# Layer 0 of a two-layer transformer: dense work in three slots of four, undivided values, and VectorE adding the causal mask to the key scores in the slot with values

**Profiler page.** One profiled execution on the slowest core, in us unless ns is written; L12 is line 12 of the kernel. 1 busy time (PEld: TensorE's weight loads), 2 busy tenths in 40 slices (PEclk: granted clock), 3 DMA queues, 4 the chain that ended last, 5 costly groups with the idle time before them and its releaser, 6 DMA issues. The chain is left out here.

```text
span 1118.2 us, 25117 instructions
## 1 busy us (share of the span) xinstructions
PE 1067.5 (95%) x7605; PEld 657.8 (59%) x7606; DVE 703.3 (63%) x2445; ACT 656.7 (59%) x1339; POOL 451.2 (40%) x521
## 2 busy tenths in 40 slices
PE   6889999999999999999999699999999999999998
PEld 3465656666666656664665445555555555555566
DVE  6866665666656576663359756656555756565668
ACT  4325454545545454547544757777777777777741
POOL 4233022212222000000220057777777777777620
PEclk9999999999999999999989989999999999999999
DMA  7501030113111121102012567574647645578387
GB/s 250 114 11 33 15 53 20 33 31 54 33 33 33 34 43 22 25 2 59 26 57 66 127 146 243 168 251 132 208 159 243 190 142 189 173 230 280 105 314 293
DMA packets 81789, 129.66 MB, mean 116 GB/s; under 512 B 32884, under 2 KB 53109, under 8 KB 81142
## 3 DMA queue, kind: packets, MB, share of 16 engines
q1 hardware_dynamic: 61852, 77.13, 24.5%
q0 software_dynamic: 15360, 47.21, 13.1%
q10 hardware_dynamic: 4448, 3.72, 1.1%
HBM read 97.57 MB, written 30.05 MB: 114 GB/s over the span
## 5 line engine op out<-in xcount | busy, mean ns | idle before, releaser
L710 DVE CUSTOM_DVE_ANT_0 a_masked<-a_ps_s,a_mask 128x512 bf16<-128x512 f32 (+3 forms) x512 | 230.3, 487 | 161.9 <-PE a_ps_s L877 159.8
L623 ACT ACTIVATE a_probs<-a_ps_e 128x512 f32<-128x512 f32 (+1 forms) x384 | 188.2, 527 | 120.8 <-PE a_ps_e L898 119.4
L1930 PE MATMUL e_ps_gu<-e_w_gu,e_xT 128*64 x640 | 208.8, 470 | 2.4 <-ACT e_s_gu L1745 1.6
L1930 PE MATMUL e_ps_gu<-e_s_gu,e_xT 128*64 128x352 f32 x640 | 208.8, 470 | 0.0
L188 POOL DMA_INDIRECT yn<-rows,inv x160 | 159.1, 994 | 120.4 <-DVE inv L1456 61.1
L1706 POOL DMA_INDIRECT y<-e_y,dst x160 | 164.4, 1028 | 58.5 <-issue 28.0
L1955 PE MATMUL e_ps_y<-e_w_d,e_hT 88*64 x640 | 151.5, 379 | 0.9 <-DVE e_hT L1822 0.9
L1955 PE MATMUL e_ps_y<-e_s_d,e_hT 88*64 88x256 f32 x640 | 151.5, 379 | 0.0
L895 PE MATMUL a_ps_e<-a_qT,a_kT 75*128 75x512 bf16 (+3 forms) x512 | 140.9, 303 | 2.1 <-ACT a_probs L623 1.6
L877 PE MATMUL a_ps_s<-a_kT,a_qT 72*128 72x512 bf16 (+3 forms) x512 | 131.9, 300 | 5.3 <-DVE a_headmax L710 2.6
L1930 PEld LDWEIGHTS e_ps_gu<-e_w_gu,e_xT 128*64 128x64 f32 x640 | 81.7, 137 | 91.9 <-issue 91.0
(11 more groups left out here) (259 smaller groups left out, 1873.1 us busy)
## 6 DMA issues: line engine op xcount, KB each, us to landing
e_w_gu<-e_gu SPq DMA_DIRECT2D x64, 352.0 KB
e_w_d<-e_down SPq DMA_DIRECT2D x64, 176.0 KB
a_qT<-qk_parts SPq DMA_DIRECT2D x45, 192.0 KB
e_w_gu<-y SPq DMA_DIRECT2D x8, 768.0 KB
qk_parts<-a_stage SPq DMA_DIRECT2D x16, 256.0 KB, 2.6
qkv<-y SPq DMA_DIRECT2D x12, 256.0 KB
e_w_d<-y SPq DMA_DIRECT2D x4, 768.0 KB
yn<-rows,inv POOLq DMA_INDIRECT x160
```

What stands on the lines that cost most here:

```text
L623: nc.scalar.activation(probs[:, i % HKV, UCOL[u]:UCOL[u + 1]], ps_e[:, (i * 3 + u) % 2, 0:w], ACT.Exp, scale=SCALE0).then_inc(exp_done, 1)
L710: ins = V.tensor_tensor_reduce(masked[:, n % 2, c:c + w], ps_s[:, n % 2, c:c + w], mask[:, T - w:T], 1.0, -3e38, ALU.add, ALU.max, headmax ...
L1930: ins = nc.tensor.matmul(ps_gu[r * SEG:(r + 1) * SEG, j % 2, 0:2 * INTER1], xT[:, j // 2 % 2, j % 2, k * P + r * SEG:k * P + (r + 1) * SEG ...
```

**Old kernel.**

| | before |
| --- | --- |
| time, median of 3 | 1124.38 us |
| profiled execution, its own time | 1120.06 us |
| its span | 1118.2 us |
| TensorE busy, whole span | 1067.5 us, 95% |
| VectorE busy, whole span | 703.3 us, 63% |
| ScalarE busy, whole span | 656.7 us, 59% |
| TensorE, VectorE, ScalarE busy from 210 to 250 us | 39.72, 26.82, 22.29 us |
| the same from 290 to 330 us | 39.73, 23.35, 18.92 us |
| granted TensorE clock from 50 to 490 us | 1.00 |
| row maxima (L710), first and last start | 43.4 and 513.6 us |
| exponentials (L623), first and last start | 81.5 and 537.9 us |
| mask matmuls (L898) | 512, 112.4 us busy |

**Task.**

```python
xn = layernorm(x)
x = x + attention0(xn, wq, wk, wv, wo) + ffn0(xn, ...)   # layer 0
xn = layernorm(x)
x = x + attention1(xn, ...) + experts(xn, ...)           # layer 1, 64 experts, top 8
```

```python
def attention0(x, wq, wk, wv, wo):     # 32 query heads, 8 key heads, head size 8
    q, k = rope(x @ wq.T), rope(x @ wk.T)
    v = x @ wv.T                       # k and v are repeated 4 times
    scores = einsum('bhtd,bhsd->bhts', q, k) / sqrt(8)
    scores = scores + triu(-inf, k=1)  # causal mask
    y = einsum('bhts,bhsd->bhtd', softmax(scores), v)
    return y @ wo.T

def ffn0(x, ...):                      # 1024 wide, with Walsh-Hadamard transforms
    x = fwht(x * SU_ug) / 64
    h = silu(x @ W_gate.T * ...) * (x @ W_up.T * ...)
    return fwht(h * SU_dp) / 64 @ W_down.T * ...
```

**Modification.** Dense work is put in three slots of every four, over two banks of its own. In the fourth slot stand the values of a whole group of four heads, in one block between the second and the third unit of key scores; the dense work comes behind the third unit and ahead of the last unit of maxima. In that slot (heads whose number is divisible by four) the mask matmuls are left out, and VectorE adds the mask in PSUM, ahead of the exponential. ScalarE takes the third exponential after its copies for the front, and those copies one slot later; the values are copied out in the slot after. Transposed values and transposed maxima move to the banks of the values and of the front. The diff is cut to its core; two lines that name the new semaphore, calls that drop an argument, and the layer's other code are left out.

```diff
@@ -199,11 +199,11 @@
     with ctx:
         HEADS = B * H0 // REP * REP
         STEPS = HEADS // HKV
-        LAG, END = 12, HEADS + 12 + 5
+        LAG, END = 12, HEADS + 12 + 3
         EARLY, OWN = TPB + 1, TPB
         FFN0 = 1
         HALF = T // 2
-        NQ, NV, NX = 3, 3, 3
+        NQ, NV, NX = 3, 3, 4
         STEPS_R, NS_ = 7, NP_ * 2 + 2
         KEYS_BY_SP, FOLDED = 1, 6
         RQ = MROW + NP_
@@ -262,26 +262,26 @@
...
-        ps_t = psum(ctx, nc, "a_ps_t", [P, TPB, P])
-        ps_f = psum(ctx, nc, "a_ps_f", [P, 512])
+        ps_f = psum(ctx, nc, "a_ps_f", [P, 2, 512])
         ps_r = psum(ctx, nc, "a_ps_r", [P, 512])
+        ps_t = ps_y[:, :].rearrange("p (a c) -> p a c", c=P)
+        ps_m = ps_r[0:HKV * TPB, 0:P]
         ps_parts = ps_r[:, :].bitcast(BF16).rearrange("p (m c) -> p m c", c=P)
-        ps_lag = ps_e[:, 1, :]
-        ps_h = (ps_f[:, :], ps_t[:, :, :].rearrange("p a c -> p (a c)"))
+        ps_h = (ps_f[:, 0, :], ps_f[:, 1, :])
 
         (id_in, const_in, mask_in, ones_in, late_in, had_in, wgu_in, wd_in, wqkv_in, scale_in, dve_step, pool_step,
          had_ready, had_copied, down_had, down_copied, w_ready, v_clear, var_ready, std_ready, rstd_ready,
          xn_dve, xn_pool, xT_ready, xT_copied, qkv_ready, qkv_copied, parts_dve, parts_pool,
          partsT_ready, staged, gu_ready, th_ready, g_ready, h_ready, down_ready, added,
          max_ready, max_done, mT_ready, neg_ready, m_rested, m_split, m_in, st_ready, exp_done, pv_done,
-         y_copied, yT_ready, den_ready, norm_done, rot_dve, rot_pool, half_ready, warm_set, pad_set) = sems(
...
@@ -299,11 +299,15 @@
         def ffn_at(s):
 
             n, c = divmod(s - FFN0, 16)
-            return (n, c) if 0 <= n < 2 * B and c < 12 else (None, None)
-
-        def dense_bank(n, i):
-
-            return ps_lag if n == 0 and i % 2 else ps_f
+            return (n, c // 4 * 3 + c % 4) if 0 <= n < 2 * B and c % 4 < 3 else (None, None)
+
+        def masked_by_dve(i):
+
+            return i % 4 == 0
+
+        def dense_bank(i):
+
+            return ps_f[:, i % 2, :]
 
         def front_at(s, c):
 
@@ -312,8 +316,10 @@
 
         def parts_at(s):
 
-            f = (s - 2) // 8 + EARLY - 1
-            return f if s % 8 == 2 and f < NT else None
+            if s == 2:
+                return EARLY - 1
+            f = (s - 6) // 8 + EARLY
+            return f if s >= 6 and s % 8 == 6 and f < NT else None
 
         def group_at(s, c):
 
@@ -392,8 +398,6 @@
             for n in range(1, NQ):
                 load_q(n)
             for n in range(STEPS + 1):
-                if n:
-                    load_maximum(n - 1)
                 if n + TPB < NT:
                     store(n + TPB)
                 m = n + 1
@@ -402,6 +406,8 @@
 
                         sp.wait_ge(stored[r], (m + TPB) // 2 * 16)
                     load_k(sp, m // TPB)
+                if n:
+                    load_maximum(n - 1)
                 if NQ <= m < STEPS:
                     load_q(m)
             late.load(sp, t, late_in)
...
                                          scale=ws_ug[:, 1, i:i + 1]).then_inc(th_ready, 1)
                     if i == NI0 - 1:
                         nc.scalar.activation(warm[:, :], ident[:, 0:1], ACT.Exp)
                     return
-                nc.scalar.activation(th[:, i % 2, :], dense_bank(n, i)[:, 0:HALF], ACT.Tanh,
+                nc.scalar.activation(th[:, i % 2, :], dense_bank(i)[:, 0:HALF], ACT.Tanh,
                                      scale=half_g[:, i:i + 1]).then_inc(th_ready, 1)
+
+            def exponential(i, u):
+                if masked_by_dve(i):
+                    act.wait_ge(masked_done, i // 4 * 3 + u + 1)
+                else:
+                    act.wait_ge(st_ready, i * 3 + u + 1)
+                w = UCOL[u + 1] - UCOL[u]
+                nc.scalar.activation(probs[:, i % HKV, UCOL[u]:UCOL[u + 1]],
+                                     ps_e[:, (i * 3 + u) % 2, 0:w],
+                                     ACT.Exp, scale=SCALE0).then_inc(exp_done, 1)
 
             act.wait_ge(half_ready, 1)
             nc.scalar.activation(warm[:, :], ident[:, 0:1], ACT.Silu)
@@ -602,7 +618,7 @@
                 n, c = ffn_at(s - 1)
                 if n is not None and c < NI0:
                     tanh(n, c)
-                y = group_at(s, 3)
+                y = group_at(s, 1)
                 if y is not None:
                     act.wait_ge(pv_done, y + 1)
                     if y:
@@ -617,21 +633,19 @@
                     elif i == 0:
 
                         act.wait_ge(w_ready, 2)
-                    for u in range(3):
-                        act.wait_ge(st_ready, i * 3 + u + 1)
-                        w = UCOL[u + 1] - UCOL[u]
-                        nc.scalar.activation(probs[:, i % HKV, UCOL[u]:UCOL[u + 1]],
-                                             ps_e[:, (i * 3 + u) % 2, 0:w],
-                                             ACT.Exp, scale=SCALE0).then_inc(exp_done, 1)
-                f = front_at(s, 1)
+                    exponential(i, 0)
+                    exponential(i, 1)
+                f = front_at(s - 1, 1)
                 if f is not None:
                     copy_xT(f)
-                f = parts_at(s)
+                f = parts_at(s - 1)
                 if f is not None:
                     copy_parts(f)
-                f = front_at(s, 3)
+                f = front_at(s - 1, 3)
                 if f is not None:
                     copy_qkv(f)
+                if 0 <= i < HEADS:
+                    exponential(i, 2)
 
         @block.vector
         def _(dve):
@@ -712,9 +726,16 @@
                                                  headmax[:, i // HKV % 2, i % HKV, q:q + 1])
                 ins.then_inc(max_done, 1)
 
+            def hide_future(i, u):
+                dve.wait_ge(st_ready, i * 3 + u + 1)
+                blocks = len(UNITS[u])
+                s3 = ps_e[:, (i * 3 + u) % 2, 0:blocks * P].rearrange("p (a c) -> p a c", c=P)
+                V.tensor_tensor(s3, s3, causal[:, :].rearrange("p (a c) -> p a c", a=1).to_broadcast([P, blocks, P]),
+                                ALU.add).then_inc(masked_done, 1)
+
             def normalize(y):
                 dve.wait_ge(yT_ready, y + 1)
-                y4 = ps_t[:, :, :].rearrange("p a (j c) -> p a j c", c=VW)
+                y4 = ps_t.rearrange("p a (j c) -> p a j c", c=VW)
                 V.reciprocal(rden[:, :, :], y4[:, :, :, HD]).then_inc(den_ready, 1)
                 dve.wait_ge(den_ready, y + 1)
                 n, G = divmod(y, 2)
...
@@ -755,18 +776,26 @@
                     if n:
 
                         dve.wait_ge(m_split, n * NP_)
-                    V.tensor_scalar(negmaxT[:, :], ps_t[0:HKV * TPB, 0, :], -1.0, None, ALU.mult)\
+                    V.tensor_scalar(negmaxT[:, :], ps_m, -1.0, None, ALU.mult)\
                      .then_inc(neg_ready, 1)
-                if s < HEADS:
-                    max_unit(s, 0)
                 n, c = ffn_at(s - 1)
                 if n is not None:
                     if c < NI0:
                         gate(n, c)
                     elif c % 2:
                         add(n, (c - NI0) // 2)
+                hide = 0 <= s - LAG < HEADS and masked_by_dve(s - LAG)
+                if hide:
+                    hide_future(s - LAG, 0)
+                if s < HEADS:
+                    max_unit(s, 0)
+                if hide:
+                    hide_future(s - LAG, 1)
                 if s < HEADS:
                     max_unit(s, 1)
+                if hide:
+                    hide_future(s - LAG, 2)
+                if s < HEADS:
                     max_unit(s, 2)
                 if FOLDED + s < 10:
                     down_piece(FOLDED + s)
@@ -786,6 +815,8 @@
 
                     if f >= 6:
                         pe.wait_ge(qkv_copied, f * 2)
+                        pe.wait_ge(neg_ready, f - EARLY)
+                        pe.wait_ge(staged, f)
                     pe.wait_ge(staged, min(f - 1, TPB))
                 ps = ps_s[:, f % 2, :] if f < EARLY else ps_r[:, :]
                 for k in range(KD):
@@ -809,9 +840,10 @@
 
             def parts_T(f):
                 pe.wait_ge(parts_dve if f in ON_DVE else parts_pool, turn(f) + 1)
-                if f >= TPB:
-
-                    pe.wait_ge(xT_copied, min(f + 2, NT))
+                if f >= EARLY:
+                    pe.wait_ge(qkv_copied, (f + 1) * 2)
+                elif f == EARLY - 1:
+                    pe.wait_ge(xT_copied, EARLY + 1)
                 if f:
                     pe.wait_ge(staged, f)
                 for m in range(NS_):
@@ -890,72 +922,57 @@
                     pe.wait_ge(exp_done, x - 1)
                 else:
                     pe.wait_ge(qkv_copied, EARLY * 2)
-                    pe.wait_ge(h_ready, NI0)
                 for a, c in UNITS[u]:
```

(100 more changed lines are left out.)

**After the run.** Change in run time: +0.52%.

The changed kernel takes 1128.74 us (median of 18 runs, 1125.68 to 1132.74) against 1122.64 us for the kernel before in 18 runs on the same chips. The ratio is 1.0052, with a 95% interval of 1.0041 to 1.0064: slower, by about 6 us. The profiled execution of the changed kernel has a span of 1128.1 us, 9.9 us more than before.

What follows compares the result with a forecast made beforehand. The prediction took TensorE to bound layer 0. Its terms, -7 - 10 - 4 + 29 + 9 + 3 - 3, gave +17 us, of which it took half, +8, for 1132 us, range 1110 to 1150.

Steps and rivals of the forecast that it cites:

- TensorE bounds layer 0, and a mask matmul costs it 0.055 us, 7 us for 128: Layer 0: TensorE is busy 39.7 of every 40 us; dropping 128 mask matmuls of 0.055 us saves 7 us.
- One block of values instead of three pieces saves 0.3 us for four heads, 10 us: Values slot: one undivided block avoids the pieces' late starts and drains, 0.3 us per four heads, 10 us for 32 groups.
- Fewer waits for the one bank of dense work, 4 us: Dense work spread over three slots in four: removes some waits on the one bank, saving 4 us.
- A wait of 0.9 us for each group behind the values: In and after the values slot: 2.2 us chain against 1.3 us of matmuls stalls TensorE 0.9 us, 29 us over 32 groups.
- 0.15 us in each of the two other slots, 9 us: Two other slots: nothing stands between second and third key unit, so TensorE waits some 0.15 us each, 9 us.
- The tail loses 3 us, the first slots give back 3: Layer 0's ends: the tail without dense work loses 3 us; first slots, lighter by three dense pieces, give back 3.
- The sum of +17 us was halved to +8: Whole kernel: terms sum to +17 us; half is taken, +8, since part of the waits replaces waits already there.
- The other side, 1108 us: ScalarE's slack hides the chain behind the copy, savings of 7, 10, 4 us stand nearly alone; faster by over 0.3%: 0.32.

**Why the kernel became slower, and the prediction came true.**

**The main cause.** Moving the mask of every fourth head from TensorE to VectorE costs about 5 us of the 6. With the mask of all heads put back on TensorE, and everything else as changed, the kernel took 1123.6 us against 1128.74, a ratio to the kernel before of 1.0011 (0.9995 to 1.0027). The mean granted clock is nearly the same in both, 0.9825 and 0.983 by the medians, so a slower clock is not what separates them. In the full loop one of the three additions per head costs: the third unit of key scores stands behind the block of values, and TensorE has only some 0.7 us of other work before it needs the exponential of that unit. With that one addition given back to TensorE, and the two others left on VectorE, the kernel took 1120.63 us. The block of values, 2.3 us long, hides the other two. With the third addition on VectorE, the way from that unit to the next head's third unit is 2.07 us and not 1.79. These 0.28 us count one of a head's four saved mask matmuls already; the other three give back 0.165 us and leave a loss of 0.115 us, 3.7 us for 32 groups. The remaining 1 to 2 us of the 5 are not split up by any run; in the profiled execution the first head, which has no block of values to hide its additions, had two waits of TensorE of 0.42 and 0.51 us, and its clock fell right after them.

**The new schedule, for its part, moved nothing on balance**, because ScalarE's order took back what it saved. With the mask on TensorE and ScalarE's copy of the values moved behind the next head's first two exponentials, the kernel took 1116.52 us, 7 us less than without that move. The kernel before took 1122.89 us beside these runs.

Step by step:

- *TensorE bounds layer 0, and a mask matmul costs it 0.055 us, 7 us for 128.* Right. The kernel with every mask on TensorE and the one with only the third unit's there differ in three such matmuls for each group of four heads, and TensorE waits alike in both: groups follow each other every 14.96 us with the three and every 14.82 us without, 0.14 us for three, a little under 3 x 0.055. The Trainium skill, "TensorE: Matmul & The Clock Gate", section "Back-to-back issue gap", states about 56 ns for an isolated 128-column matmul at full clock, which the trace's 0.055 to 0.06 us bears out. The same section states about 81 ns for a stream that loads weights ahead of each matmul; here each mask matmul has a weight load of its own and still takes the smaller figure, and so do eight bf16 pairs of 128 columns in a row elsewhere in the loop (89.91 to 90.36 us in the changed kernel, 0.056 us each), so the measurement decides.
- *One block of values instead of three pieces saves 0.3 us for four heads, 10 us.* The mechanism was right, the term too small: 2.87 us for the pieces with their gaps against 2.38 us for the block with its gap, 0.49 us, 16 us in all.
- *Fewer waits for the one bank of dense work, 4 us.* About right: TensorE's weight loads waited 6.7 us for VectorE's gate before and 2.0 us after.
- *A wait of 0.9 us for each group behind the values: addition, exponential, copy of the values, next exponential.* The links and their order were right, and 2.2 us was forecast for the chain where the trace has 2.07. Work between is 1.3 us, 1.4 where a transposition of maxima stands in it, so the waits are 0.77 or 0.66 us, about 23 us in all and not 29. No link is far off. Scores to exponential take 0.65 us where 0.70 was forecast (0.25 and 0.45); without the addition they take 0.38 us, so the hand-over to VectorE adds 0.27. Exponential to copy takes 0.28 where 0.4 was forecast, copy to the next exponential 0.48 and not 0.59, since ScalarE starts the next instruction before the end on record of the last, and from there to the scores 0.66 and not 0.55. And it is not one wait but two: the mask makes the one ahead of the second unit, 0.36 us; the copy of the values makes the one ahead of the third, 0.41 us, with the mask on either engine.
- *0.15 us in each of the two other slots, 9 us.* Right: 0.13 and 0.14 us in the two slots read.
- *The tail loses 3 us, the first slots give back 3.* The tail lost 4.8 us: about 3, and 1.7 more because its last block of values took 4.05 us where the kernel before needed 2.36, since TensorE's granted clock had fallen. The next stage lost 1.5 us in the same way. The clock was not foreseen. The first slots gave back nothing in the end. Their first exponential came 1.4 us earlier (80.1 against 81.5 us), but the dense work left out ahead of it follows within the first 16 heads, and these heads together took 4.6 us more (52.0 against 47.4), with the first head's waits and a fall of the clock right behind them. With the mask on TensorE they took 47.7 us.
- *The sum of +17 us was halved to +8, since part of the waits replaces older ones.* The reason has some support, the half was a guess. At their measured sizes the loop's terms, -7 - 16 - 5 + 23 + 9, come to +4 us for 128 heads, so +3 for the 96 heads behind the first 16. There the changed kernel was 0.9 us faster. So about 4 us of older waits went with the change, an estimate by difference; no run takes them apart.
- *+8 us forecast, 6 measured.* The sign and the size are in part luck. The forecast saw the loss in the full loop, and in the profiled executions the full loop lost nothing: nearly all of the 9.9 us of span lies in the first 16 heads (4.6), the tail (4.8) and the next stage (1.5), less 1.2 in the rest of the loop. The forecast savings were 7 us too small for the block of values and the dense bank, the forecast waits 6 us too large, and the slow clock was missing. What was right is the mechanism that the exchange itself loses by the third unit's chain.
- *The other side, 1108 us, if ScalarE's slack hides the chain behind the copy.* That slack exists but not in that order. With the copy moved behind the next head's first two exponentials, the loop lost 12.3 us and the kernel took 1120.66 us; with the mask also on TensorE, 1116.52 us.

**What to carry to other kernels.**

An operation may be moved from the bound engine to a slack one if other work of the bound engine covers the hand-over; ask this for each instance and not for the sum. Here two additions in three were free in the full loop, and the third cost more than all the matmuls saved; where the covering work was missing, in the first head, they were not free either. When the order of the bound engine changes, put the other engines' copies behind whatever it will wait for next. And look at the stages where the bound engine runs thin after a change: time saved in the full loop can go to a lower clock in the tail (the loop was 12.3 us shorter with the copy moved, the tail 6.9 us longer).

**What the runs showed that was not expected.**

TensorE's clock fell more often in layer 0 of the changed kernel than in the one before. One fall stands behind the first head's key scores, another in the tail. The first head has no block of values in its slot, so nothing hides VectorE's additions. TensorE waits for them twice, and the dense work behind runs slowly:

```profile
80.78 0.28 PE L926 MATMUL a_ps_e<-a_qT,a_kT 75*128 75x256 bf16 x1 [0.42 <-ACT a_probs L611]
...
81.68 0.39 PE L926 MATMUL a_ps_e<-a_qT,a_kT 75*128 75x512 bf16 x1 [0.51 <-ACT a_probs L611]
...
83.38 3.38 PE L987 MATMUL a_ps_f<-a_w_down,a_hT 128*128 128x256 f32 x8
```

Its busy time by windows (TensorE, its weight loads, VectorE, ScalarE, GpSimd, then granted clock, DMA share and GB/s):

```profile
80.00:82.00 2.00, 1.07 (x8) 0.39 (x6) 2.00 (x10) 1.57 (x5) 0.00 (x0) 1.00 0.00 0
82.00:84.00 2.00, 1.95 (x13) 1.29 (x12) 1.61 (x8) 1.81 (x5) 1.85 (x3) 0.71 0.00 0
84.00:86.00 2.00, 2.00 (x6) 1.60 (x5) 0.08 (x2) 0.01 (x1) 1.77 (x4) 0.50 0.00 0
```

The same eight dense matmuls take 1.94 us at full clock (269.33 us). The profiled execution with the copy of the values moved shows the same fall here. The two with all masks on TensorE have neither the waits nor the fall, and the one with only the third unit's mask there has the waits (0.42 and 0.45 us) but not the fall.

In the tail TensorE has no maxima scores and waits for ScalarE between short bursts. In the changed kernel, TensorE's timeline around the last block of values:

```profile
542.61 0.28 PE L926 MATMUL a_ps_e<-a_qT,a_kT 75*128 75x256 bf16 x1 [0.35 <-ACT a_probs L611]
...
543.52 4.05 PE L943 MATMUL a_ps_y<-a_probs,a_v_pad 128*32 128x512 f32 x32 [0.56 <-ACT a_probs L611]
548.28 0.66 PE L953 MATMUL a_ps_y<-ident_sb,a_y_raw 128*128 128x128 f32 x4 [0.71 <-ACT a_y_raw L627]
```

And the windows around it, in the same columns:

```profile
530.00:538.00 8.00, 6.40 (x63) 2.86 (x62) 1.58 (x5) 5.10 (x12) 0.00 (x0) 1.00 0.05 11
538.00:541.00 3.00, 1.85 (x17) 1.14 (x16) 0.55 (x2) 2.33 (x6) 0.00 (x0) 1.00 0.01 3
...
543.00:545.00 2.00, 1.48 (x8) 0.46 (x12) 0.00 (x0) 0.37 (x2) 0.00 (x0) 0.66 0.04 8
545.00:547.00 2.00, 2.00 (x24) 1.19 (x20) 0.00 (x0) 0.00 (x0) 0.00 (x0) 0.50 0.00 0
...
551.00:553.00 2.00, 2.00 (x6) 1.52 (x7) 0.12 (x1) 0.00 (x0) 0.00 (x0) 0.50 0.00 0
```

In the kernel before, the window ahead of its last block of values:

```profile
535.00:538.00 3.00, 2.93 (x29) 1.30 (x30) 0.24 (x1) 2.87 (x7) 0.00 (x0) 1.00 0.01 3
```

TensorE was busy 1.85 of 3 us before the fall, and the granted clock reads 0.50, the lower of its two levels (1.2 instead of 2.4 GHz), over the block of values and again early in the next stage. In the kernel before, TensorE was busy 2.93 of 3 us there, and the clock stayed at 1.00 to the end of layer 0. The Trainium skill, "TensorE: Matmul & The Clock Gate", section "What's actually happening", has a throttled default state that activity releases and names these two levels; the trace agrees with both levels. None of the waits of TensorE in the changed kernel's last slots shown here is over 0.71 us, so the fall came among short waits, with no long one before it. But such waits alone do not decide it: with every mask on TensorE the same last waits (0.36, 0.56 and 0.71 us) stand in the tail, and its last block of values took 2.36 us:

```profile
536.07 2.36 PE L943 MATMUL a_ps_y<-a_probs,a_v_pad 128*32 128x512 f32 x32 [0.56 <-ACT a_probs L611]
```

What brings the fall in one execution and not in another stays open.

The fall is not the same in each kernel: with the copy of the values moved behind the next head's first two exponentials it came already between 510 and 516 us and slowed three blocks of values (4.50, 3.50 and 4.50 us), while its next stage took 23.8 us as in the kernel before. This is most of why that kernel and the changed one, whose loops differ by 12.3 us, differ by only 8 in time. Whether keeping TensorE busy in the tail would save these microseconds was not tried.
